# Token embedding, attention and quantised feed-forward on eight cores: another order of loads and of the first products

## The diff under test

SyncE asks for `idx` first. GpSimd gathers 16 rows of the table (row 0) into a spare tile before `idx` is waited for. The third q/k chunk is asked for ahead of `spos`; `spos` and the fourth chunk no longer wait for the gathers to land, only for GpSimd to have issued them. `xs` is scaled in four parts, one behind each gather, and each part is transposed when it is there. On TensorE the convolution stands ahead of the third chunk's products. The splits of `conv_w` and `spos` go from VectorE to ScalarE (hi), GpSimd (`conv_lo`) and VectorE (`spos_lo`). The exponentials of the two softmaxes are written to PSUM banks in place of SBUF tiles.

```diff
+REHEARSED = 16
+        first_row = sb("first_row", [P, 1], I32)
+        spare = sb("spare", [P, E])
+        exp_bank = (tr[0], tok[0])
...
+            sp.dma_start(idx[:, :], x_idx).then_inc(idx_loaded, 16)
             sp.dma_start(raw_qk[:, 0, 0, :], wqk[0:P, 0, :]).then_inc(q0_loaded, 16)
-            sp.dma_start(idx[:, :], x_idx).then_inc(idx_loaded, 16)
             pair(raw_qk, wqk, 1, qk_loaded)
             sp.dma_start(pos_sb[:, :, :], pos.rearrange("(j p) e -> p j e", p=P)).then_inc(pos_loaded, 16)
             sp.dma_start(conv_f[:, :, :], conv_w).then_inc(conv_loaded, 16)
             sp.dma_start(conv_bias[:, :], conv_b.rearrange("(p a) -> p a", a=1)).then_inc(conv_loaded, 16)
-            sp.dma_start(spos_f[:, :, :], spos).then_inc(conv_loaded, 16)
             pair(raw_qk, wqk, 2, qk_loaded)
-            sp.wait_ge(gathered[NT - 1], 16)
+            sp.wait_ge(gathers_asked, 1)
+            sp.dma_start(spos_f[:, :, :], spos).then_inc(spos_loaded, 16)
             pair(raw_qk, wqk, 3, qk_loaded)
...
             def constants():
+                pool.memset(first_row[:, :], 0).then_inc(consts, 1)
...
+            def rehearse_gather():
+                pool.indirect_dma_start(
+                    spare[0:REHEARSED, :], None, emb,
+                    bass.IndirectOffsetOnAxis(ap=first_row[0:REHEARSED, :].bitcast(U32), axis=0)).then_inc(rehearsed, 16)
...
+            def tell_gathers_asked():
+                pool.sem_inc(gathers_asked, 1)
+
+            def conv_lo_part():
+                pool.wait_ge(xs_ready, NT)
+                pool.wait_ge(conv_hi_ready, 1)
+                pool.tensor_tensor(conv_lo[:, :, :], conv_f[:, :, :], conv_hi[:, :, :].bitcast(F32), ALU.subtract)\
+                    .then_inc(conv_lo_ready, 1)
...
             constants()
+            rehearse_gather()
             gather()
+            tell_gathers_asked()
+            conv_lo_part()
             wqk2_lo_part(1)
...
+            def conv_hi_part():
+                act.wait_ge(conv_loaded, 2 * 16)
+                copy(conv_hi[:, :, :], conv_f[:, :, :]).then_inc(conv_hi_ready, 1)
+
+            def spos_hi_part():
+                act.wait_ge(spos_loaded, 16)
+                copy(spos_hi[:, :, :], spos_f[:, :, :]).then_inc(spos_hi_ready, 1)
...
             weight_hi(raw_qk, wqk_hi, 1, qk_loaded, wqk_hi_ready)
+            conv_hi_part()
+            tok_x()
             weight_hi(raw_qk, wqk_hi, 2, qk_loaded, wqk_hi_ready)
-            tok_x()
             tok_exp_rows(0, xs)
+            spos_hi_part()
             weight_hi(raw_qk, wqk_hi, 3, qk_loaded, wqk_hi_ready)
-            act.wait_ge(conv_loaded, 3 * 16)
             tok_conv()
...
             def tok_x():
-                pe.wait_ge(xs_ready, 1)
                 for j in range(NT):
+                    pe.wait_ge(xs_ready, j + 1)
                     ins = pe.transpose(tok[0][:, cols(j)], xs[:, j, :], ident[:, :])
                 ins.then_inc(x_ps, 1)
...
             def tok_ext(n):
                 pe.wait_ge(sel_lo_ready, n + 1)
                 if n:
-                    pe.wait_ge(tok_exp, 2)
+                    pe.wait_ge(tok_norm, 2)
+                else:
+                    pe.wait_ge(spos_lo_ready, 1)
...
             tok_x()
+            tok_conv()
             qk_terms(2, (0, 1))
-            tok_conv()
             tok_sel(0)
...
             def tok_xs():
                 dve.wait_ge(pos_loaded, 16)
                 for j in range(NT):
                     dve.wait_ge(gathered[j], 16)
-                dve.scalar_tensor_tensor(out=flat(xs), in0=flat(xs), scalar=EMB_SCALE, in1=flat(pos_sb),
-                                         op0=ALU.mult, op1=ALU.add).then_inc(xs_ready, 1)
-                dve.wait_ge(xs_ready, 1)
+                    dve.scalar_tensor_tensor(out=xs[:, j, :], in0=xs[:, j, :], scalar=EMB_SCALE, in1=pos_sb[:, j, :],
+                                             op0=ALU.mult, op1=ALU.add).then_inc(xs_ready, 1)
+
+            def tok_xs_max():
+                dve.wait_ge(xs_ready, NT)
                 dve.tensor_reduce(nmx[:, 0, :], xs[:, :, :], AX_X, ALU.max, negate=True).then_inc(tok_max, 1)
...
-            small_parts()
             tok_xs()
             tok_x_lo()
+            tok_xs_max()
             tok_softmax(0)
+            spos_lo_part()
             wqk_lo_part(3)
```

More of the change, by code:

```diff
@@ L157, in program @@
         idx_loaded = sem("idx_loaded")
+        rehearsed = sem("rehearsed")
         gathered = [sem(f"gathered{j}") for j in range(NT)]
@@ L160, in program @@
         conv_loaded = sem("conv_loaded")
+        spos_loaded = sem("spos_loaded")
+        gathers_asked = sem("gathers_asked")
         affine_loaded = sem("affine_loaded")
@@ L171, in program @@
         small_split = sem("small_split")
+        conv_hi_ready = sem("conv_hi_ready")
+        conv_lo_ready = sem("conv_lo_ready")
+        spos_hi_ready = sem("spos_hi_ready")
+        spos_lo_ready = sem("spos_lo_ready")
         wk0_hi_ready = sem("wk0_hi_ready")
@@ L307, in constants @@
                 pool.memset(x_lo[:, 0:PAD].bitcast(F32), 0.0).then_inc(consts, 1)
-                pool.wait_ge(consts, 7)
+                pool.wait_ge(consts, 8)
                 pool.affine_select(out=ident[:, :], in_=ident[:, :], compare_op=ALU.not_equal, fill=1.0,
@@ L464, in tok_exp_rows @@
                 for j in range(NT):
-                    ins = act.activation(ex[n][:, j, :], src[:, j, :], ACT.Exp, bias=nmx[:, n, j:j + 1],
+                    ins = act.activation(exp_bank[n][:, cols(j)], src[:, j, :], ACT.Exp, bias=nmx[:, n, j:j + 1],
                                          accum_out=esum[:, n, j:j + 1])
@@ L679, in tok_conv @@
             def tok_conv():
-                pe.wait_ge(small_split, 6)
+                pe.wait_ge(conv_lo_ready, 1)
                 pe.wait_ge(x_lo_ready, 1)
@@ L791, in scores @@
                                   start=(c == 0 and t == 0), stop=False)
+                if n == 0:
+                    pe.wait_ge(small_split, 2)
                 pe.matmul(s_bank[i][:, cols(i)], ident_bf[:, :], mask_bf[:, :], start=False, stop=True)\
@@ L870, in _ @@
             qk_terms(1, (0, 1, 2))
-            pe.wait_ge(consts, 9)
+            pe.wait_ge(consts, 10)
             tok_x()
+            tok_conv()
             qk_terms(2, (0, 1))
-            tok_conv()
             tok_sel(0)
@@ L936, in constant_parts, with spos_lo_part @@
             def constant_parts():
-                dve.wait_ge(consts, 9)
+                dve.wait_ge(consts, 10)
                 dve.tensor_copy(ident_bf[:, :], ident[:, :]).then_inc(small_split, 1)
                 dve.tensor_copy(mask_bf[:, :], mask_f[:, :]).then_inc(small_split, 1)
[L941 to L947, removed]
+            def spos_lo_part():
+                dve.wait_ge(spos_hi_ready, 1)
+                sub(spos_lo[:, :, :], spos_f[:, :, :], spos_hi[:, :, :]).then_inc(spos_lo_ready, 1)
             def wk0_hi():
@@ L981, in tok_softmax @@
                 dve.wait_ge(tok_rec, n + 1)
-                dve.tensor_tensor(ex[n][:, :, :], ex[n][:, :, :], spread(ersum[:, n, :]), ALU.mult)\
+                dve.tensor_tensor(ex[n][:, :, :], exp_bank[n][:, :].rearrange("p (j e) -> p j e", j=NT),
+                                  spread(ersum[:, n, :]), ALU.mult)\
                    .then_inc(tok_norm, 1)
```

## What the kernel has to compute

```python
# tok: x is (8, 512) token numbers
x = emb_table[sequences] * sqrt(128) + positional_encoding      # (B, 512, 128)
x = transpose(x, (0, 2, 1))                                      # (B, 128, 512)
xc = conv1d(pad_left(x, 2), conv_w) + conv_b                     # 3 taps
y0 = concat([x,  einsum('bjt,jk->bkt', softmax(x,  axis=1), spos0)])
y1 = concat([xc, einsum('bjt,jk->bkt', softmax(xc, axis=1), spos1)])
h = concat([y0, y1])                                             # (B, 512, 512)
# attention on layernorm(h), float32, causal
q, k, v = x_norm @ wq, x_norm @ wk, x_norm @ wv
h = h + softmax(mask(q @ k.T * scale)) @ v @ wo + layernorm(h)
# feed-forward: int8 quantised layernorm(h) @ int8 quantised weight, scaled, plus bias
h = h + ffn(layernorm(h))
```

## Where the time went without the edit

| | |
|---|---|
| time, median of 3 runs | 95.05 us (93.49 to 95.61) |
| profiled execution, its own time | 93.53 us |
| its span, slowest of 8 cores | 91.7 us (cores 88.5 to 91.7) |
| TensorE matmul busy | 80.3 us, 88% |
| VectorE busy | 62.3 us, 68% |
| GpSimd busy | 50.2 us, 55% |
| ScalarE busy | 43.7 us, 48% |
| bytes moved by DMA | 7.49 MB |

### Its profile

How to read it: one execution, slowest core, us unless ns; L and a number is a source line. 1 busy time by engine, 2 the same in 40 slices (tenths; PEclk the granted TensorE clock), 3 DMA queues, 4 the chain that set the end, 5 groups by cost and what they waited for, 6 DMA issues and landing times.

```text
span 91.7 us, 1314 instructions; the slowest of 8 cores (88.5 to 91.7 us)
## 1 busy us (share of the span) xinstructions
PE 80.3 (88%) x451; PEld 65.7 (72%) x452; DVE 62.3 (68%) x115; ACT 43.7 (48%) x94; POOL 50.2 (55%) x75
## 2 busy tenths in 40 slices
PE   5959932999999989999999997999999999998810
PEld 5927712788888758887799976979999877764500
DVE  0162459384559958988999449978468728789860
ACT  4024040854897938657264022224239558568400
POOL 5018739430799987887910340029980900767860
PEclk9999999589999999999999999999999999999998
DMA  0979626979899000000000000000000000030035
GB/s 19 249 202 308 206 75 195 304 247 298 227 297 155 3 0 0 4 0 7 7 0 0 0 0 0 0 0 0 7 0 0 0 0 0 0 114 0 0 135 208
DMA packets 4214, 7.49 MB, mean 82 GB/s; under 512 B 944, under 2 KB 1968, under 8 KB 4208
## 3 DMA queue, kind: packets, MB, share of 16 engines
q1 hardware_dynamic: 3792, 6.76, 26.5%
q0 software_dynamic: 128, 0.26, 1.2%
q10 hardware_dynamic: 288, 0.39, 1.2%
HBM read 6.36 MB, written 1.05 MB: 81 GB/s over the span
## 4 chain that ended last, share of the span: by engine, by line
PE 45%; POOL 15%; DVE 13%; issue 10%; DMA 7%; ACT 5%; DVEq 0%; SPq 0%; POOLq 0%; ACTq 0%
POOL wvo_lo L338 9%; PE acc L651 6%; PE acc L741 6%; PE tr L790 5%; DMA idx<-in_x_idx 5%; DVE ex L1149 4%; PE acc L712 3%; PE acc L764 3%; PE acc L864 3%; DMA xs<-in_emb,idx 3%; PE tok L790 3%; PE acc L817 3%; POOL xs L318 3%; PE acc L809 3%; PE acc L810 3%
## 5 line engine op out<-in xcount | busy, mean ns | idle before, releaser
L338 POOL TENSOR_TENSOR wvo_lo<-raw_vo,wvo_hi 128x512 fp32r<-128x512 f32 x6 | 8.9, 1527 | 4.4 <-ACT wvo_hi L451 4.4
L451 ACT ACTIVATE wqk_hi<-acc 128x512 fp32r<-128x512 f32 x8 | 4.8, 599 | 13.2 <-PE acc L764 6.7
L651 PE MATMUL acc<-zt_hi,qk_hi 128*128 128x256 f32 x32 | 9.2, 286 | 0.0
L651 PE MATMUL acc<-zt_lo,qk_hi 128*128 128x256 f32 x32 | 9.0, 281 | 0.0
L651 PE MATMUL acc<-zt_hi,qk_lo 128*128 128x256 f32 x32 | 9.0, 281 | 0.0
L451 ACT ACTIVATE wqk_hi<-raw_qk 128x1024 fp32r<-128x1024 f32 (+1 forms) x4 | 3.8, 948 | 8.3 <-DMA raw_qk<-in_wqk 8.3
L318 POOL DMA_INDIRECT xs<-in_emb,idx x4 | 4.7, 1176 | 5.1 <-DMA idx<-in_x_idx 4.2
L506 ACT ACTIVATE zt<-tok,bet,gam 128x128 f32<-128x128 f32 x16 | 6.0, 461 | 2.5 <-PE tok L753 2.5
L378 POOL TENSOR_SCALAR raw_qk<-raw_qk 128x512 f32<-128x512 f32 x4 | 2.9, 725 | 7.4 <-issue 7.4
L931 DVE TENSOR_TENSOR wqk_lo<-acc,wqk_hi 128x512 fp32r<-128x512 f32 x8 | 5.3, 671 | 1.8 <-ACT wqk_hi L451 1.8
L764 PE MATMUL acc<-vo_hi,zt_hi 128*128 128x512 f32 x16 | 6.4, 400 | 0.0
(11 more groups left out here) (187 smaller groups left out, 250.2 us busy)
## 6 DMA issues: line engine op xcount, KB each, us to landing
raw_vo<-in_wvo SPq DMA_DIRECT2D x4, 512.0 KB, 8.0
raw_qk<-in_wqk SPq DMA_DIRECT2D x3, 512.0 KB, 6.0
raw_qk<-in_ffn_w SPq DMA_DIRECT2D x1, 1024.0 KB, 8.3
out<-raw_vo SPq DMA_DIRECT2D x3, 256.0 KB, 2.1
raw_qk<-in_wqk SPq DMA_DIRECT2D x1, 256.0 KB, 4.4
raw_qk<-in_wqk ACTq DMA_DIRECT2D x1, 256.0 KB, 4.6
pos_sb<-in_pos SPq DMA_DIRECT2D x1, 256.0 KB, 8.1
fb_bc<-in_ffn_b SPq DMA_DIRECT2D x1, 256.0 KB, 9.2
```

Of the source, the lines that this page charges most:

```text
L338: pool.tensor_tensor(wvo_lo[:, c, a, :], raw_vo[:, c, a, :], wvo_hi[:, c, a, :].bitcast(F32), ALU.subtract).then_inc(wvo_lo_ready, 1)
L451: return act.activation(dst, src, ACT.Copy, **kw)
L651: ins = pe.matmul(out_ap, l, r, start=(n == 0), stop=(n == len(terms) - 1))
```

## On the chip

Slower: a run takes 4.5% more time than it did.

With the change the kernel takes 98.35 us (median of 4 runs, 97.61 to 98.89) against 95.22 us before (93.49 to 95.61). The ratio is 1.0447, 95% interval 1.0281 to 1.0613: slower by about 4.5%. Some executions are slow, many with the cores of one die at a granted clock near 0.83: ratios leave them out, and the kernel before with only the wait changed, in which two to four cores of every run stood so, is read from its other cores alone.

A forecast was written before the change was run, and what follows sets the result against it. TensorE was taken to bound the kernel, standing 3.3 us for the scaled rows and then slowed by the clock. The sum was 95.05 less about 3.0, 92.0 us, range 90.2 to 93.9.

The forecast's parts named there:

- land at about 11.8: Embedding-row gathers: four, issued about 1.3 us apart after an earlier idx, all landed at about 11.8 us, against 13.56 before.
- the date of the fourth chunk: Weight loads: the fourth q/k chunk is asked for some 4 us earlier, so the weights keep up.
- the idle time is paid twice: TensorE before the convolution: 3.3 us standing, then about 1.7 us lost to a 0.57 clock; ceiling near 5 us.
- strongest counter-case: Idle still drops the clock and chunk transfers delay gathers and positions by 2 us: gain under 1 us, about 94.3 us.
- its own end of 18.4 to 19.5: TensorE: convolution and two third-chunk terms end near 18.4 to 19.5 us, against 21.3 before, 1.8 to 3.3 earlier.
- Later work shifts bodily: Everything after the convolution and third chunk's two terms: should move earlier as a whole, by the time gained there.
- The scale in four parts: Scaling of xs: only a quarter, 0.45 us, follows the last rows, so the last transpose ends near 12.6, not 16.4.
- is only moved: The convolution on TensorE, 2.1 us: placed elsewhere in the order, with no gain claimed from the convolution itself.
- The first product of the q chunk: TensorE's start: a cost, since q0 is issued 0.4 us later and TensorE's first product waited for it.
- The spare gather: GpSimd, before the real gathers: pays the first gather's 1.80 us (others 0.94 to 1.02) and its start ahead of time.
- GpSimd's six subtractions: GpSimd work of 8.9 us on the chain of waits: can begin earlier too, a further gain.

## Review

### Why the prediction was wrong

The prediction was 92.0 us (90.2 to 93.9) and a gain; the kernel took 98.35 us, 4.5% longer.

**The main cause** is the one condition under which SyncE (the engine whose queue issues the loads) asks for the bulk of the weights. Before, the fourth q/k chunk and the v/o chunks were held until the gathered embedding rows had landed; with the change they are asked for as soon as the gathers are issued, and the rows then share full DMA engines with up to 2.6 MB of weights that nobody needs yet. GpSimd's signal does not even mark the issue of all four: it came at 6.6 us, and the third and fourth gather began at 8.23 and 9.48 us, behind `spos` and the fourth chunk (asked for at 6.66 and 7.03). With that one wait put back in the changed kernel, it took 92.98 us, 0.65% less than before (ratio 0.9935, 0.9891 to 0.9979). With that one wait changed in the kernel before, the slowest of the cores that can be compared spans 96.4 to 97.2 us instead of 91.7.

**The step that failed** is the landing of the rows. The prediction took it that four gathers issued earlier would "land at about 11.8". That leaves the last one about the 2.4 us that it took in the kernel before (from 11.14 to 13.56 us). That 2.4 us was itself a product of the wait that the change takes away: before, the loads in flight were nearly done when the last gather was issued (the third chunk landed at 12.4 us). Even in the kernel before, the gather that took longest on that core took 6.1 us. With the change the gathers took 7.1 to 9.5 us on the slowest core, 8.1 us for the last, and its rows came at 17.6 instead of 13.6 us. A duration from a trace was carried to a place where its condition no longer held. With it went the date of the fourth chunk: it was put some 4 us earlier than before, behind the gathers, and was asked for at 7.03 instead of some 13.6 us, ahead of half of them. Whether a signal that really comes with the last gather's start (9.48 us) would have been late enough was not tried.

Not all of the miss is the removed wait. With that wait put back the last part of the rows could still be scaled only from 12.7 to 13.7 us on the eight cores, with the third chunk in flight beside the earlier gathers. So nearly 2 of the 5.8 us by which the rows missed 11.8 on the slowest core were there without it.

While TensorE mostly stood (12.80 to 20.00 us), the DMA engines were busy 0.99 of the time and moved 335 GB/s, so asking earlier could only change who is served first. The Trainium skill, page "DMA: Bandwidth & Descriptors", section Bandwidth, gives about 358 GB/s for each core when both cores of a memory domain stream; the trace comes close to it (351 GB/s between 15.5 and 19.5 us). The same page, section "Queues, rings and completion order", says that each DMA engine takes turns between its queues, packet by packet. Taken alone this would let a 64 KB gather through quickly. The trace does not bear that out: while the last one was out, 8.12 us, some 2.3 MB passed (8.12 us at 287 GB/s). What the trace does show is that a gather lands about when the bulk asked for ahead of it does. The last gather landed within 1.0 us of the fourth chunk on all eight cores, though it began 1.9 to 2.8 us after that chunk was asked for (on the slowest core at 17.6 and 17.4 us); in the kernel before, the first gather landed at 12.6 us, the third chunk at 12.4. Why a small gather waits that long is not settled here.

**The size of the loss**, core 0 after against core 4 before, up to the first transpose of `z` (38.61 against 34.02, 4.6 us):
- TensorE's waits for `xs` and the convolution's input are 5.7 us (4.2 and 1.5) instead of 3.3: 2.4 us.
- The clock. The prediction had it that the idle time is paid twice, and that a shorter wait pays less. The mechanism is right and it worked the other way. The stretch at 0.50, the lower level (1.2 GHz), costs 2.0 us (20 to 24), the one at 0.92 0.6 us, and the 1.6 us of work before 20 us, at about half clock, some 0.7: about 3.3 against 1.7 before, so 1.6 us more. With small products in the waits the clock stayed at 1.00 on six of eight cores and the median core took 1.5 us less, though the rows were as late as ever.
- The second q/k chunk lands later too: its hi part starts at 8.23 instead of 7.70 us and its products end 0.5 us later, with the third chunk asked for 0.5 us earlier and the gathers going on beside it.

Together 4.5 of 4.6 us. The terms overlap a little and are of different cores, so they are no exact sum.

The Trainium skill, page "TensorE: Matmul & The Clock Gate", Part 1, says that the array's default state is the throttled one and that activity releases it; the runs agree, with 0.50 behind the waits on the slowest core and 1.00 on six of eight cores where the waits were filled.

**The other side was named, but too cheaply.** The prediction's strongest counter-case was that chunk transfers delay the gathers by 2 us, at 94.3 us. It took the 2 us off the planned gain of 3. The rows in fact came some 6 us later than planned (17.6, not 11.8). A smaller slip stands in the sum: before, the convolution behind the third chunk's two terms ended at 21.69 us, and the prediction's 21.3 is the start of its last product, so its own end of 18.4 to 19.5 is 2.2 to 3.3 us earlier, not 1.8 to 3.3.

**What held.** Later work shifts bodily: 4.6 us at the first transpose of `z`, 4.7 us at the end of the span. The scale in four parts takes 0.29 us a piece, so only that follows the last rows. That the convolution "is only moved" held within the noise: with it alone put back behind the third chunk's two terms the changed kernel took 97.78 us (ratio 1.0470), and the wait only changed its name.

**What did not.** The first product of the q chunk is not later (5.91 against 5.92 us), although its load is issued 0.4 us later. The spare gather was to save the first gather's 1.80 us. The first real gather does take only 0.98 to 1.07 us on all eight cores, but on five of them one or two later ones take 1.5 us or more, and the mean over the 32 gathers fell only from 1.27 to 1.16 us. A slow gather is one that begins while VectorE subtracts: the last one on the slowest core (9.48 to 11.36 us) began inside a subtraction from 9.32 to 10.55. Most of the earlier start comes from `idx`, which was in at 4.28 instead of 5.50 us. The fourth chunk's earlier request had no use, since ScalarE makes its hi part at 22.30 us, behind the work on x. GpSimd's six subtractions for the v/o weights, which were to begin earlier, began later (25.89 instead of 23.50 us).

**How far the other parts go.** With the wait back, `idx` first, the split scale and the new order together bring 0.65%, not the 3% forecast: the last gather begins 2.5 us earlier on the slowest core (8.60, not 11.14) but lands no earlier (13.65, not 13.56), since it now shares the engines with the third chunk, asked for at 3.75 us. Holding that chunk as well let the last gather land in 2.5 to 3.7 us and still cost time (95.12 us, ratio 1.0159), as TensorE then waited 1.6 us for the chunk itself on a slow core. What each of these parts brings alone was not measured.

### What to carry to other kernels

A wait on the queue of loads can look like waste and be what keeps a small, urgent transfer quick: before it is removed, ask which transfer on the critical path then shares the engines, and price that transfer by a row in which the engines were equally full. Bulk that is needed late is requested when the urgent data is in, not when that has merely been requested; bulk that is needed next has to go ahead, as holding the third chunk showed. And where TensorE stands idle before dense work, price the idle time and the half clock behind it together, in both directions.

### What the runs showed of the hardware

- The last gather of 64 KB took 2.5 to 3.7 us from its start to landing on the eight cores where all weights behind the second chunk were held, and 3.1 to 5.1 us with the third chunk in flight. In the changed kernel the gathers whose landing the trace shows took 6.2 to 10.4 us.
- A semaphore that GpSimd's sequencer raises behind four gathers rose at 6.6 us, 0.2 us into the second (6.42): it says that the instructions were handed over, not that their transfers had begun.
- How long GpSimd works on a gather goes with VectorE. In the changed kernel 10 of the 32 gathers began while VectorE ran a subtraction of 128x1024 float32 that went on for more than 0.1 us. They took 1.20 to 1.88 us, and each ended 0.81 to 0.82 us after the subtraction did. The other 22 took 0.94 to 1.07 us. In the kernel before, the first gather took 1.80 to 1.82 us on all eight cores and ended 1.16 to 1.17 us after a subtraction; against the 0.82 above this leaves some 0.35 us, by estimate, that may belong to the first use. No run moved the subtraction, so this is read from the times and not shown by an edit. In the run that held the third chunk too, the four cores with late rows are those whose last gather began inside such a subtraction (1.5 to 1.9 us, not 0.94).
- `idx`, 2 KB and the first load of all, took 2.3 to 3.7 us from the start of its issue to landing on the five cores of the changed kernel where the trace shows it (3.55 on the slowest), against 3.3 to 4.3 on the eight cores as the second.
- In the kernel before, the clock fell between 12 and 20 us on three of eight cores only (3, 4 and 6, at 0.79), and these were the three slowest (91.4 to 91.7 us). With the change it fell on all eight. In these two profiled runs the slowest core, which sets the time, is thus one whose idle time dropped its clock.
